# Attention values on 32-column tiles of the matrix array, and the latent keys and values on 64x32 tiles

## The chip, the cores and the metric

The kernel runs on one core of a Trainium2 chip. The metric is the device time of one execution in microseconds (us): 481.89 us as the median of three runs (481.75 to 482.86). Engines are named as the profile names them: PE is TensorE's matmul, PEld its weight load, DVE is VectorE, ACT is ScalarE, POOL is GpSimd, SP the engine that issues the DMAs.

## What is computed

Three residual layers follow each other, for 32 batch elements of 64 rows and width 256, all in fp32 but for the last layer:

```python
x = x + xattn(layernorm(x), ctx, ctx)   # 1601 context keys and 64 new ones, one head of 256
x = x + attn(layernorm(x))              # causal, 16 heads of 16, keys and values from a latent of 64
x = x + ffn(layernorm(x))               # 256 -> 1024 -> 256, weights in {-1,0,1}, activations in 8 bits
# xattn: softmax(q k^T / 16) v, with k = [ctx; x wk^T], v = [ctx; x wv^T], then wo
# attn:  c = x W_dkv^T; k = c W_uk^T; v = c W_uv^T
```

The keys and the values of the first layer are the same context tensor. It is read from memory twice, once with the width on the partitions (for the scores) and once with the keys on the partitions (for the values), and that is most of the kernel's traffic.

## The kernel before

Two batch elements make a pair, 128 rows; there are 16 pairs. Each stage of a pair is a small function, and each engine has its order of all stages of all pairs written out by hand (PE's in lines 759 to 834). The orders overlap about six pairs: in the middle, `step(t)` runs the scores of one pair beside the values of the one before, the latent attention of older pairs and the feed-forward layer of still older ones. Semaphores carry every dependence, and each engine takes its instructions in order.

PE's stages use the 128x128 array in several forms, which the profile prints as rows*columns:

- `scores` (L379): 128*32. The 64 rows of a batch element are two quarters of queries. For each, four groups of keys go to the four quarters of the columns (`quarter(g)`), 417 keys each.
- `sum_values` (L389): 128*64. Thirteen chunks of 128 keys for each pair (four calls: `values0` to `values2` with four chunks, `values3` with one). For each chunk one matmul for each batch element `b`: the weights are 64 columns of transposed probabilities, the moving tensor the chunk's 256 value columns, and the sum stays in bank 5, on the half of the partitions that belongs to `b`.
- `add_sums` (L471) and `gather_latent_max` (L604): 128*32. `gather_max` (L463): 32*128.
- `latent_scores` (L582, L590) and `latent_values` (L626, L631): 64*32.
- `latent_keys_values`: 64*128. The lower half of the rows holds the latent and makes the values (L560, 256 columns into bank 3), the upper half makes the keys (L562, twice 128 columns into bank 5). ACT copies both out (L1263, L1269).
- all projections and transposes (L360, L366, L372, L395, L534, L649, L704, L715): 128*128.

Each fp32 call shows in the profile as two weight loads and two matmuls; the 32 calls of L379 of one pair are 64 matmuls.

SP issues all data transfers in its own written order (lines 304 to 346): the loads of a pair's context wait until PE has done with the buffer's last content (`scores_mm0`, `values_mm0` and their like).

Of the kernel before, what the change touches and what calls it, by code (L numbers as in the profile page):

```python
# [11 lines left out]
P = 128  # L12
HALF = 64
QUARTER = 32
D = 256
# [22 lines left out]
def perceiver_kernel(nc, x, ctx_new, ctx_old, ctx_rows, ctx_tail, ctx_last, consts, wq, wk, wv, wo,  # L38
# [5 lines left out]
    with ExitStack() as ctx:  # L44
        def sb(name, shape, dt=F32):
            return ctx.enter_context(nc.sbuf_tensor(name, shape, dt))
# [8 lines left out]
        w_ukv_sb = sb("w_ukv_sb", [P, D])  # L55
# [33 lines left out]
        prob_t = sb("prob_t", [P, CHUNKS, 4, QUARTER])  # L89
# [6 lines left out]
        ckv_t, k2_t = sb("ckv_t", [P, P]), sb("k2_t", [P, DC, P])  # L96
# [30 lines left out]
        def bank(n):  # L127
            return PS[:, n * BANK:(n + 1) * BANK]
# [49 lines left out]
        def due(p, each=1):  # L178

            return each * (min(p, pairs - 1) + 1)  # L180

        def due_half(p, each):

            return each * (p // 2 + 1)
# [166 lines left out]
        def _(pe):  # L351
            def half(b):
                return slice(HALF * b, HALF * b + HALF)

            def quarter(i):
                return slice(QUARTER * i, QUARTER * i + QUARTER)
# [18 lines left out]
            def scores(p, b):  # L375
                for d in range(DC):
                    for i in (2 * b, 2 * b + 1):
                        for g in range(4):
                            mm = pe.matmul(bank(i)[quarter(g), 0:SLOTS], q_t[:, d, quarter(i)],  # L379
                                           ctx_t_sb[p % 2][b][:, g, d, :], start=(d == 0), stop=(d == DC - 1))  # L380
                mm.then_inc(s[f"scores_mm{b}"], 1)

            def sum_values(dst, p, n, start, stop):
                chunks = range(4 * n, min(4 * n + 4, CHUNKS))
                for c in chunks:
                    for b in range(2):
                        rows = mixed_sb[p % 2][b][:] if n == 3 else\
                            rows_end_sb[b][:, c - 8, :] if n == 2 else rows_sb[p % 2][b][:, c, :]
                        mm = pe.matmul(dst[half(b), 0:D], prob_t[:, c, 2 * b:2 * b + 2, :], rows, start=start and c == chunks[0],  # L389
                                       stop=stop and c == chunks[-1], skip_group_check=True)  # L390
                mm.then_inc(s[f"values_mm{n}"], 1)

# [56 lines left out]
            @each_pair  # L449
            def scores1(p):  # L450
                pe.wait_ge(s["k_made"], due(p))
                pe.wait_ge(s["q_made"], due(p))
                pe.wait_ge(s[f"ctx_t_in1{p % 2}"], due_half(p, 32))
                if p >= 6:
                    pe.wait_ge(s["y_scaled"], due(p - 6))
                scores(p, 1)
# [17 lines left out]
            @each_pair  # L474
            def values0(p):
                pe.wait_ge(s[f"rows_in0{p % 2}"], due_half(p, 32))
                sum_values(bank(5), p, 0, start=p in (1, 3, 12, 14), stop=p == 15)

            @each_pair
            def values1(p):  # L480
                if p >= 2:
                    pe.wait_ge(s["k2_t_made"], due(p - 2))
                pe.wait_ge(s[f"rows_in1{p % 2}"], due_half(p, 32))
                sum_values(bank(5), p, 1, start=p == 2, stop=p in (4, 5, 6, 7, 8, 9, 10, 11))

            @each_pair
            def values2(p):
                if p >= 2:
                    pe.wait_ge(s["k2_t_made"], due(p - 2))
                pe.wait_ge(s["rows_in2"], due(p, 32))  # L490
                sum_values(bank(5), p, 2, start=p in (0, 11, 13, 15), stop=p == 1)
# [54 lines left out]
            @each_pair  # L546
            def latent_keys_values(p):
                pe.wait_ge(s["ckv_made"], due(p))
                if 3 <= p < 15:
                    pe.wait_ge(s["hq_t_made"], due(p - 3))  # L550
                if 2 <= p < 9:
                    pe.wait_ge(s["gated1"], due(p - 2))
                if p == 10:
                    pe.wait_ge(s["gated1"], due(p - 2))
                if p >= 12:
                    pe.wait_ge(s["gated1"], due(p - 2))
                pe.wait_ge(s["o1_made"], due(p + 1))
                if p == 13:
                    pe.wait_ge(s["hidden_made0"], due(p - 2))
                pe.matmul(bank(3)[:, 0:D], ckv_t[half(0), :], w_ukv_sb[half(0), :], start=True, stop=True, skip_group_check=True)  # L560
                for e in range(DC):
                    mm = pe.matmul(bank(5)[:, e * P:(e + 1) * P], w_ukv_sb[half(1), e * P:(e + 1) * P], ckv_t[half(1), :],  # L562
                                   start=True, stop=True, skip_group_check=True)
                mm.then_inc(s["kv2_mm"], 1)

            @each_pair
# [161 lines left out]
            def step(t):  # L728
                scores1(t - 11)
                values2(t - 12)  # L730
                gather_max(t - 11)
                gather_latent_max(t - 14)
                values0(t - 12)
                values1(t - 12)
                add_sums(t - 11)
                turn_xq(t - 15)
                turn_xn1(t - 10)
                turn_xn2(t - 13)
                turn_hq(t - 16)
                turn_o1(t - 12)  # L740
                gate_1(t - 15)
                keys(t - 10)
                latents(t - 13)
                up_1(t - 15)
                gate_0(t - 15)
                cross_out(t - 12)
                latent_values(t - 14)
                latent_keys_values(t - 13)
                down(t - 16)
                new_values(t - 10)  # L750
                queries(t - 10)
                up_0(t - 15)
                latent_queries(t - 13)
                latent_out(t - 14)
                latent_scores(t - 13)
                values3(t - 11)
                scores0(t - 10)

            turn_xn1(0); keys(0); queries(0); scores0(0)
            scores1(0); gather_max(0); turn_xn1(1); new_values(0)  # L760
            keys(1); queries(1); new_values(1); add_sums(0)
            scores1(1); scores0(1); values2(0); values1(0)
            gather_max(1); values0(0); turn_xn1(2); values3(0)
            queries(2); keys(2); new_values(2); turn_o1(0)
            add_sums(1); scores1(2); cross_out(0); scores0(2)
            values0(1); gather_max(2); turn_xn2(0); values3(1)
            values1(1); turn_xn1(3); sum_gate_up(0); add_sums(2)
            values2(1); keys(3); turn_o1(1); latents(0)
            new_values(3); latent_queries(0); latent_keys_values(0); queries(3)
            values1(2); scores1(3); cross_out(1); latent_scores(0)  # L770
            scores0(3); values0(2); gather_max(3); gather_latent_max(0)
            values2(2); values3(2); turn_xn2(1); turn_xn1(4)
            turn_o1(2); add_sums(3); keys(4); latent_queries(1)
            latents(1); new_values(4); cross_out(2); queries(4)
            latent_keys_values(1); latent_values(0); scores1(4); latent_out(0)
            latent_scores(1); scores0(4); values0(3); gather_max(4)
            values2(3); gather_latent_max(1); values1(3); values3(3)
# [883 lines left out]
```

## Time and profile before

| what | value |
|---|---|
| timed, median of 3 | 481.89 us |
| the profiled execution's own time | 481.17 us |
| its span, first to last instruction | 478.8 us |
| PE busy | 430.0 us (90%), 6308 matmuls and as many weight loads |
| DVE, ACT, POOL busy | 314.3, 196.9, 192.2 us |
| data moved | 119.63 MB |

The span is what the trace covers; 2.4 us of the execution's own time lie around it. Time is counted on the trace from the span's start. A group of matmuls has the start of its first and the length until the modelled end of its last, which overlaps the next group; so the time that a group costs is read from start to start.

### The profile page before, as it was taken

To read this page: it belongs to the slowest core of one execution; us is meant where nothing else is said; L and a number is where in the kernel's file an instruction comes from. 1 tells how busy PE (TensorE), PEld (TensorE's weight loads), DVE (VectorE), ACT (ScalarE), POOL (GpSimd) and SP (SyncE) were. 2 spreads that over 40 slices of the span, in tenths; PEclk is the share of its full clock that TensorE was granted. 3 is DMA by queue.
4 is the path that set the end of the run, shared out by engine and by line. 5 is a ranking of instruction groups with operands and counts; after the bars stand their busy time and mean duration, and the time that the engine had idled before them with its cause. 6 is when DMAs were issued, how large, how long until landed. Compare 5 with 4: busy or idle time off the path is not lost.

```text
span 478.8 us, 15018 instructions
## 1 busy us (share of the span) xinstructions
PE 430.0 (90%) x6308; PEld 276.9 (58%) x6308; DVE 314.3 (66%) x635; ACT 196.9 (41%) x475; POOL 192.2 (40%) x300
## 2 busy tenths in 40 slices
PE   0769999999999999999999999998999999987752
PEld 0444475746575674857575756566575757665421
DVE  0122456467787667777787775685767788888862
ACT  2432231515362443526262635344352636354532
POOL 1302165152725435444435273244714442745321
PEclk9979999999999999999999999999999999998887
DMA  8999999995479795959599899798594532100000
GB/s 319 402 400 356 361 388 343 400 339 177 178 282 383 245 353 190 345 197 363 205 355 370 300 374 305 294 304 316 165 356 132 188 124 90 35 14 1 25 0 22
DMA packets 49297, 119.63 MB, mean 250 GB/s; under 512 B 4560, under 2 KB 31696, under 8 KB 48848
## 3 DMA queue, kind: packets, MB, share of 16 engines
q1 hardware_dynamic: 49232, 118.69, 69.7%
q8 instruction: 50, 0.82, 0.7%
q14 instruction: 15, 0.12, 0.1%
HBM read 116.57 MB, written 2.10 MB: 248 GB/s over the span
## 4 chain that ended last, share of the span: by engine, by line
PE 85%; DVE 4%; issue 4%; ACT 2%; POOL 2%; DMA 2%; SPq 1%; POOLq 0%; DVEq 0%; ACTq 0%
PE PS L379 20%; PE PS L389 19%; PE PS L366 10%; PE PS L372 9%; PE PS L395 6%; PE PS L590 3%; PE PS L715 3%; PE PS L360 2%; PE PS L626 2%; PE PS L631 2%; DMA x_ln<-in_x 2%; PE PS L534 2%; PE PS L560 1%; PE PS L704 1%; PE PS L582 1%
## 5 line engine op out<-in xcount | busy, mean ns | idle before, releaser
L379 PE MATMUL PS<-ctx_t_sb,q_t 128*32 128x417 f32 x1024 | 95.9, 515 | 4.3 <-issue 3.1
L194 POOL TENSOR_TENSOR k_heads<-k_t,consts_sb 128x512 f32<-128x512 f32 x32 | 34.2, 1080 | 92.4 <-ACT k_t L1263 92.4
L1236 ACT ACTIVATE prob<-PS,minus_max 128x417 f32<-128x417 f32 x64 | 38.0, 608 | 74.0 <-DVE minus_max L873 74.0
L379 PEld LDWEIGHTS PS<-ctx_t_sb,q_t 128*32 128x32 f32 x1024 | 32.7, 109 | 57.6 <-issue 56.1
L389 PE MATMUL PS<-rows_sb,prob_t 128*64 128x256 f32 x512 | 60.6, 383 | 0.0
L1419 POOL TENSOR_SCALAR var_eps<-mean_var 128x1 f32<-128x1 f32 x48 | 10.6, 221 | 115.9 <-DVE mean_var L841 115.9
L389 PEld LDWEIGHTS PS<-rows_sb,prob_t 128*64 128x64 f32 x512 | 34.9, 137 | 19.2 <-issue 3.1
L1305 ACT ACTIVATE hidden<-hidden,numbers 128x1024 f32<-128x1024 f32 x16 | 18.4, 1148 | 57.8 <-DVE numbers L1047 57.8
L1424 POOL TENSOR_SCALAR xn<-x,mean_var,rstd 128x256 f32<-128x256 f32 x32 | 39.9, 1246 | 2.2
L845 DVE STREAM_TRANSPOSE prob_t<-prob 128x1024 f32<-128x1024 f32 (+1 forms) x32 | 32.9, 1034 | 3.6 <-ACT prob L1236 2.5
L972 DVE RECIPROCAL o_t<-PS 128x256 f32<-128x256 f32 x16 | 28.1, 1755 | 10.7 <-PE PS L631 10.1
L1421 POOL TENSOR_TENSOR rstd<-var_eps,minus_half 128x1 f32<-128x1 f32 x48 | 30.5, 634 | 4.0
L389 PE MATMUL PS<-rows_end_sb,prob_t 128*64 128x256 f32 x256 | 31.1, 385 | 0.0
L867 DVE TENSOR_REDUCE max<-PS 128x2 f32<-128x834 f32 x16 | 16.4, 1026 | 18.0 <-PE PS L379 18.0
L389 PEld LDWEIGHTS PS<-rows_end_sb,prob_t 128*64 128x64 f32 x256 | 17.0, 136 | 13.7 <-issue 6.5
L360 PE MATMUL PS<-consts_sb,xn 128*128 128x128 f32 x64 | 11.9, 290 | 14.5 <-POOL xn L1424 14.5
L861 DVE TENSOR_REDUCE max<-PS 128x2 f32<-128x834 f32 x16 | 16.3, 1021 | 9.4 <-PE PS L379 9.4
L395 PE MATMUL PS<-w_up_q,xq_t 128*128 128x512 bf16 x64 | 19.6, 395 | 1.6 <-issue 1.1
L395 PE MATMUL PS<-w_gate_q,xq_t 128*128 128x512 bf16 x64 | 19.6, 408 | 0.9 <-ACT xq_t L1289 0.9
L715 PE MATMUL PS<-w_down_q,hq_t 128*128 128x256 bf16 x128 | 18.4, 291 | 2.3 <-ACT hq_t L1310 2.3
L1424 POOL TENSOR_SCALAR xn<-x_ln,mean_var,rstd 128x256 f32<-128x256 f32 x16 | 19.8, 1237 | 1.4
L366 PE MATMUL PS<-xn_t,wk_sb 128*128 128x128 f32 x128 | 19.4, 299 | 0.9 <-ACT xn_t L1210 0.9
(134 smaller groups left out, 895.8 us busy)
## 6 DMA issues: line engine op xcount, KB each, us to landing
rows_sb<-in_ctx_rows SPq DMA_DIRECT2D x64, 512.0 KB, 8.0
ctx_t_sb<-in_ctx_old SPq DMA_DIRECT2D x32, 834.0 KB, 9.0
ctx_t_sb<-in_ctx_new SPq DMA_DIRECT2D x32, 770.0 KB, 11.1
rows_end_sb<-in_ctx_rows SPq DMA_DIRECT2D x32, 512.0 KB, 6.1
x_ln<-in_x SPq DMA_DIRECT2D x16, 128.0 KB, 10.2
last_sb<-in_ctx_last SPq DMA_DIRECT2D x32, 64.0 KB, 8.9
mixed_sb<-in_ctx_tail SPq DMA_DIRECT2D x32, 64.0 KB, 6.0
x_res<-in_x SPq DMA_DIRECT2D x16, 128.0 KB, 7.5
```

The lines of the kernel that those rows point to most:

```text
L194: return eng.tensor_tensor(dst, src.rearrange("p (b k) -> p b k", b=2).unsqueeze(2).to_broadcast([P, 2, GH, HALF]), head_rows.unsqueeze(1) ...
L366: mm = pe.matmul(dst[:, e * P:(e + 1) * P], w[:, d, e * P:(e + 1) * P], src_t[:, d, :], start=(d == 0), stop=(d == DC - 1))
L372: mm = pe.matmul(dst, src_t[:, d, :], w[:, d, :], start=(d == 0), stop=(d == DC - 1))
L379: mm = pe.matmul(bank(i)[quarter(g), 0:SLOTS], q_t[:, d, quarter(i)], ctx_t_sb[p % 2][b][:, g, d, :], start=(d == 0), stop=(d == DC - 1))
L389: mm = pe.matmul(dst[half(b), 0:D], prob_t[:, c, 2 * b:2 * b + 2, :], rows, start=start and c == chunks[0], stop=stop and c == chunks[-1], ...
L395: mm = pe.matmul(dst, xq_t[:, d, :], w[:, d, n * BANK:(n + 1) * BANK], start=(d == 0), stop=(d == DC - 1))
L715: mm = pe.matmul(bank(2)[:, 0:D], hq_t[:, c, :], w_down_q[:, c, :], start=(c == 0), stop=(c == IC - 1))
L845: return dve.transpose(prob_t[:, lo:hi].rearrange("p c i q -> p i c q"), src)
L972: dve.reciprocal(out_t(), latent_out(P)).then_inc(s["rsum2_made"], 1)
L1236: ins = act.activation(prob[:, i, 1:1 + SLOTS], bank(i)[:, 0:SLOTS], ACT.Exp, bias=minus_max[:, i:i + 1], scale=1.0 / D ** 0.5, accum_out= ...
L1421: pool.tensor_tensor(rstd[n][:], var_eps[n][:], minus_half[:], ALU.pow).then_inc(s[f"rstd_made{n}"], 1)
L1424: pool.tensor_scalar(dst[:], src[:], mean_var[n][:, 0:1], rstd[n][:], ALU.subtract, ALU.mult)\
```

## The change

`sum_values` splits each batch element's matmul into its two quarters of queries: four matmuls with 32 columns of weights where two with 64 were, each streaming the same 256 value columns. `latent_keys_values` splits its matmuls into the four quarters of columns too, so that all are 64*32: four for the values, eight for the keys, instead of one and two. What is computed, where it lands, and the order of all stages stay. `scores1` has one more wait: from the third pair on for ACT's copy of the latent values of the pair three before.

```diff
             def sum_values(dst, p, n, start, stop):
                 chunks = range(4 * n, min(4 * n + 4, CHUNKS))
                 for c in chunks:
-                    for b in range(2):
+                    for i in range(4):
+                        b = i // 2
                         rows = ...
-                        mm = pe.matmul(dst[half(b), 0:D], prob_t[:, c, 2 * b:2 * b + 2, :], rows, start=start and c == chunks[0],
+                        mm = pe.matmul(dst[quarter(i), 0:D], prob_t[:, c, i, :], rows, start=start and c == chunks[0],
                                        stop=stop and c == chunks[-1], skip_group_check=True)
             def scores1(p):
                 pe.wait_ge(s["k_made"], due(p))
                 pe.wait_ge(s["q_made"], due(p))
+                if p >= 3:
+                    pe.wait_ge(s["v_heads_made"], due(p - 3))
             def latent_keys_values(p):
-                pe.matmul(bank(3)[:, 0:D], ckv_t[half(0), :], w_ukv_sb[half(0), :], start=True, stop=True, skip_group_check=True)
+                for i in range(4):
+                    pe.matmul(bank(3)[quarter(i), 0:D], ckv_t[half(0), quarter(i)], w_ukv_sb[half(0), :],
+                              start=True, stop=True, skip_group_check=True)
                 for e in range(DC):
-                    mm = pe.matmul(bank(5)[:, e * P:(e + 1) * P], w_ukv_sb[half(1), e * P:(e + 1) * P], ckv_t[half(1), :],
-                                   start=True, stop=True, skip_group_check=True)
+                    for i in range(4):
+                        mm = pe.matmul(bank(5)[quarter(i), e * P:(e + 1) * P], w_ukv_sb[half(1), e * P + QUARTER * i:e * P + QUARTER * (i + 1)],
+                                       ckv_t[half(1), :], start=True, stop=True, skip_group_check=True)
```

## Rows read from the trace of the kernel before

**Rows 1.** The page: PE's busy time; DMA busy in tenths, 40 slices.
```profile
PE 430.0 (90%) x6308; PEld 276.9 (58%) x6308; DVE 314.3 (66%) x635; ACT 196.9 (41%) x475; POOL 192.2 (40%) x300
DMA  8999999995479795959599899798594532100000
```
**Rows 2.** Waits of PE: total us, times, longest.
```profile
PE PS L379 <- issue: 3.1, 3, 1.2
...
PE PS L395 <- issue: 1.1, 1, 1.1
...
PE PS L560 <- issue: 0.5, 1, 0.5
```
**Rows 3.** One step of the middle by windows: length, busy (and count), clock, DMA share, GB/s.
```profile
205.28:230.86 25.58, 25.58 (x396) 16.79 (x395) 19.05 (x40) 11.54 (x29) 11.65 (x19) 1.00 0.80 281
```
**Rows 4.** Timeline of PE in that step: start, us, line, form, count.
```profile
205.28 5.81 PE L379 MATMUL PS<-ctx_t_sb,q_t 128*32 128x417 f32 x64
211.02 1.95 PE L389 MATMUL PS<-rows_end_sb,prob_t 128*64 128x256 f32 x16
212.90 0.40 PE L463 MATMUL PS<-max,consts_sb 32*128 32x4 f32 x8
213.23 0.33 PE L604 MATMUL PS<-smax,consts_sb 128*32 128x32 f32 x16
213.49 3.67 PE L389 MATMUL PS<-rows_sb,prob_t 128*64 128x256 f32 x32
217.10 0.24 PE L471 MATMUL PS<-prob,consts_sb 128*32 128x2 f32 x8
...
222.76 0.70 PE L631 MATMUL PS<-prob_t,one_block 64*32 64x128 f32 x30
223.39 0.48 PE L560 MATMUL PS<-w_ukv_sb,ckv_t 64*128 64x256 f32 x1
...
224.04 1.05 PE L715 MATMUL PS<-w_down_q,hq_t 128*128 128x256 bf16 x8
...
229.22 1.13 PE L590 MATMUL PS<-k_heads,q_t 64*32 64x128 f32 x64
230.28 0.65 PE L389 MATMUL PS<-mixed_sb,prob_t 128*64 128x256 f32 x4
230.86 5.81 PE L379 MATMUL PS<-ctx_t_sb,q_t 128*32 128x417 f32 x64
```
**Rows 5.** Timeline of PE: values beside values, and one half of the scores.
```profile
42.22 1.95 PE L389 MATMUL PS<-rows_end_sb,prob_t 128*64 128x256 f32 x16
44.00 1.90 PE L389 MATMUL PS<-rows_sb,prob_t 128*64 128x256 f32 x16
...
57.16 3.01 PE L379 MATMUL PS<-ctx_t_sb,q_t 128*32 128x417 f32 x32 [0.68 <-DVE x L918]
60.10 1.95 PE L389 MATMUL PS<-rows_sb,prob_t 128*64 128x256 f32 x16
```
**Rows 6.** Timeline of ACT at 95 us: a copy of the latent values.
```profile
94.89 0.37 ACT L1269 COPY v_heads<-PS 128x256 f32<-128x256 f32 x1 [1.67 <-PE PS L562]
```
**Rows 7.** Timeline of PE: scores of one call, cut in two.
```profile
96.07 1.60 PE L379 MATMUL PS<-ctx_t_sb,q_t 128*32 128x417 f32 x14
98.69 2.26 PE L379 MATMUL PS<-ctx_t_sb,q_t 128*32 128x417 f32 x18 [1.02 <-issue]
```
**Rows 8.** Windows from one such cut to the next, columns as in rows 3.
```profile
98.65:155.65 57.00, 55.77 (x870) 35.26 (x870) 42.81 (x90) 21.45 (x56) 27.21 (x42) 1.00 0.77 269
155.65:172.22 16.57, 16.03 (x248) 10.91 (x248) 11.18 (x26) 8.25 (x22) 4.92 (x7) 1.00 0.81 287
172.22:286.55 114.33, 113.50 (x1732) 74.22 (x1731) 85.34 (x172) 49.83 (x124) 54.39 (x85) 1.00 0.85 301
```
**Rows 9.** DMA queues: packets, MB, share of 16 engines; that of the instructions.
```profile
q8 instruction: 50, 0.82, 0.7%
```
**Rows 10.** Window of 5 us ahead of the first cut, columns as in rows 3.
```profile
92.60:97.60 5.00, 5.00 (x128) 3.36 (x127) 1.64 (x2) 3.32 (x7) 1.70 (x2) 1.00 1.03 389
```

## The prediction

> **What bounds the kernel now.** I read the page first: PE is busy 90% of the span, the next engine 66% [rows 1]. Then the windows of one step in the middle: PE is busy in all of its 25.58 us, at the full clock (granted 1.00, the 2.4 GHz level), and the DMA engines in 80% of it [rows 3]. Then PE's waits: behind the start and ahead of the tail hardly any is for another engine; 4.7 us are called "issue", for which no semaphore stands (3.1 + 1.1 + 0.5, five times) [rows 2]. So between some 36 and 425 us a microsecond less on PE is a microsecond less in total. I took the rest from PE's timeline, from start to start [rows 4, 5].
>
> **Pace and switches.** Sixteen value matmuls cost 1.88 us (211.02 to 212.90), 32 cost 3.61 (213.49 to 217.10) [rows 4]: 16 more cost 1.73, so two halves side by side take 0.216 us and a block 0.15 us beyond that. With the same form behind it, a block of 16 costs 1.78 (42.22 to 44.00) [rows 5]: 0.05 is the entry (the first weights are not hidden), 0.10 the exit, and neither appears between blocks of one form. Scores: 64 cost 5.74 [rows 4], 32 cost 2.94 (57.16 to 60.10) [rows 5], so four quarters of 417 columns take 0.350 us, and the overhead is 0.14: a smaller entry, 0.02 to 0.03, and an exit of 0.11 with a form change behind. The rate of the columns is the same in both forms: 0.350/417 and 0.216/256 are 0.84 ns each. The change is thus no saving inside the blocks: twice the matmuls, twice as many side by side, same 0.216 us. What it saves is changes of form.
>
> **Values, blocks' edges.** I counted PE's written order. Before, 13 scores blocks stand ahead of values: 13 x (0.11 + 0.05) = 2.1 us. Sixteen `gather_latent_max` or `add_sums` stand ahead of values; their exit is not separately seen, I take 0.09 (nearest: the 0.10 of values; bounds 0 and 0.10): 16 x 0.14 = 2.2. Behind values stand 8 scores, 8 x (0.10 + 0.02) = 1.0, and 16 of the two small stages, 16 x (0.10 + 0.03) = 2.1. These 53 changes vanish. Nineteen entries from another form stay and get 0.026 cheaper, 0.5 us; 24 exits stay and may get 0.014 dearer, as scores' exit is, -0.3. Together 7.6 us; with the bounds of the small exits 6.2 to 7.8.
>
> **Values, the pace.** It rests on four quarters running 256 columns like 417. Bounds: 0.216 us (scores' rate) and 0.243 us if each round shows its weight load. The latter is what 64*32 does: 64 matmuls in 1.06 us (229.22 to 230.28) [rows 4], eight side by side, less an exit of 0.09 is 0.133 us a round of 128 columns, 0.027 above the rate of the scores. I take 0.216, because 128*32 is exactly the form of the scores; the other end costs 416 rounds x 0.027 = 11.2 us. Issue is no bound: 54 ns for each matmul are wanted, and L590 issues one each 17 ns.
>
> The Trainium skill, "TensorE: Matmul & The Clock Gate", section "Back-to-back issue gap", knows a sequencer bound of about 62 ns for each matmul with hardware decode off. By that, as an estimate, the values would cost 8 ns x 1664 = 13 us more; L590's 17 ns in this trace [rows 4] exclude it.
>
> **Latent keys and values.** Now 0.65 us (223.39 to 224.04) [rows 4]: an entry of about 0.11 (128 columns of weights against 64 and 0.05), two passes of 0.216, an exit of 0.10. After: the halves of the rows work side by side; the keys' eight matmuls of 128 columns in two passes are four rounds of 0.133, so 0.53, plus entry 0.03 and exit 0.09. Bounds: 0.43 if the loads hide, 0.96 if keys follow values. I take 0.53: 16 x 0.10 dearer, -1.6 us. But in 9 places it follows `latent_values`, now of the same form: 9 x (0.09 + 0.11) = 1.8; in 2 it precedes it, 0.25; the other 7 entries are 0.08 cheaper, 0.6. Net 1.0 saved (bounds 2.6 saved, 5.9 lost).
>
> Sum of the edges: **8.6 us**, some 0.65 of each 25.58 us step.
>
> **The added wait.** Queued behind it are the second half of the scores and all of PE. ACT's copy is 8 to 10 us old in the steps; the tightest place is the fourth pair's: copy ends 95.26 [rows 6], scores start 96.07 [rows 7]. With PE ahead of it faster by 0.2 us, 0.6 are left. Cost nothing; if ACT's neighbours were late, under 1 us once. The orders of the other queues and the DMAs issued do not change; loads are released earlier by as much as PE runs earlier.
>
> **What the instructions cost.** The five "issue" waits lie inside blocks: 14 scores, 1.02 us of nothing, 18 scores [rows 7]. No semaphore stands there. From cut to cut PE has executed 870 + 870, 248 + 248 and 1732 + 1731 matmuls and loads [rows 8]. That is 7, 2 and 14 times 248. And 50 packets of instructions, 16.4 KB each, come over the DMA engines [rows 9], one for each 252 of PE's 12,616 matmuls and loads. So PE's program arrives in blocks of about 250, and PE stands still where it has run one up before the next has come. Ahead of the first cut 255 went in 5.0 us with the DMA engines full (share 1.03) [rows 10], and 1.02 were lost: the next block takes about 6 us there.
>
> The change adds 832 x 2 instructions for the values and 288 x 2 for the latents, 2240, 18% more: 59 packets. In the step 932 instead of 791 in 24.9 us: a block lasts 6.6 us on average instead of 8.0, against a need of 6. It is uneven: `latent_values` (192) with the latent keys and values (48 instead of 12) and `down` (16) make 256 instructions in 2.8 us. A block that is just these is 3.2 us short; cut in the middle, two blocks are each 0.5 us short. Mean about 1.8 us a step, now 0.6 (4.7 over eight steps). DMA is that full in nine or ten steps of the 16 (nines up to slice 28) [rows 1], and not in every one of these is this stretch inside the full part; I take 6 steps' worth of the difference for sure, 1.2 x 6 = 7.2 us. Bounds: 0.9 (stalls grow only with the count) and 14 (2.0 in each of ten steps, less what there is).
>
> **Sum** against the profiled execution: 481.2 - 8.6 + 7.2 = 479.8 us. It lay 0.7 below the median of the runs shown, so 479.8 is 0.4% below that median.
>
> **Rivals.**
> (a) The fetch of instructions stays about as it is (+0.9): 473.5 us. For it: most of the 16 fast stretches pass without a cut now. Against: the counts between the cuts [rows 8], which tie them to the number of instructions.
> (b) The fetch grows to its upper bound, +14: 486.6 us, slower. Place: the stretch of latent values, keys and `down`, and the values behind `gather_latent_max` in full DMA. It decides from the point where a step loses 0.9 us more than now, since a step gains 0.65 over 13 steps and only ten or so lose. For it: a block is as short as the need. Against: a PE that stands releases loads later, so DMA is emptier when it asks.
> (c) Four quarters do not hide their weight loads: +11.2, less short blocks as values get slower, say +4: 481.2 - 8.6 + 11.2 + 4 = 487.8. For it: 64*32 shows its loads. Against: 128*32 with 417 columns does not. The Trainium skill has a rule of that kind ("TensorE: Matmul & The Clock Gate", "Measured speedup vs the span model"): weight loads overlap running matmuls only where the row group differs, which 128-row tiles never do. The rows of the scores above speak against it.
> (d) The exit and entry are not of the form but of each block, so nothing is saved: 481.2 + 7 = 488. Against it: 42.22 to 44.00 has no exit [rows 5].
>
> **Chances.** Forecast with its own range of 476 to 484: 0.55. (a) 0.20, (b) 0.15, (c) 0.05, (d) 0.05. A measurement of this kernel tells 0.3% (1.45 us) from no change: faster is below 480.4, slower above 483.3. Of the forecast's 0.55 I give 0.30 to faster, 0.19 to the same, 0.06 to slower. Faster 0.30 + 0.20 = 0.50; same 0.19; slower 0.06 + 0.25 = 0.31. Range 472 to 486.7: the low end takes in (a) with the latents' bound, the high end (b), and leaves out (c), (d) and the edges.
>
> **What would show it.** Values: 16 of them become 32, from start to start 1.73 to 1.75 us between scores and `gather_latent_max`, and scores to values 5.61 instead of 5.74. If it is 1.94, (c). The latents' block: 0.62 with 24 matmuls, and L631 to L560 0.10 shorter. Issue waits: 10 to 14 of them with 12 us in place of 5 with 4.7, at multiples of about 250 instructions, most behind L626. If they stay at 5 us, (a); at 18, (b). Packets of queue 8: 59. If PE waits for ACT's copy ahead of `scores1`, or for a context load, I overlooked a cover. The step without a cut should be 24.9 us.

## The result, and the profile after

The changed kernel takes 486.46 us against 482.37 us of the kernel before in the same comparison, 20 runs of each; the ratio is 1.008 with a 95% interval of 1.006 to 1.010. It is slower by 0.8%, where I had forecast faster. The profiled execution took 486.42 us, its span is 484.6 us: 5.8 us more than the 478.8 us of before.

The page of the changed kernel, its engines and its queue of instructions:

```profile
PE 427.5 (88%) x7428; PEld 278.4 (57%) x7428; DVE 314.6 (65%) x635; ACT 197.5 (41%) x475; POOL 192.1 (40%) x300
...
q8 instruction: 59, 0.97, 0.8%
```

Its waits of PE, columns as in [rows 2]:

```profile
PE PS L390 <- issue: 4.5, 3, 2.6
...
PE PS L379 <- issue: 2.4, 2, 2.0
...
PE PS L396 <- issue: 2.1, 1, 2.1
...
PE PS L372 <- issue: 1.1, 1, 1.1
PE PS L564 <- issue: 1.1, 1, 1.1
PE PS L637 <- issue: 1.0, 1, 1.0
PE PS L568 <- issue: 1.0, 1, 1.0
PE PS L379 <- DMA ctx_t_sb<-in_ctx_new: 0.6, 1, 0.6
PE PS L390 <- DMA mixed_sb<-in_ctx_tail: 0.5, 1, 0.5
PE PS L596 <- issue: 0.2, 1, 0.2
```

PE has 1120 more matmuls and as many more weight loads and is nevertheless busy 2.5 us less [rows 1]. But it waits on "issue", for which no semaphore stands, 11 times with 13.4 us in place of 5 times with 4.7 [rows 2]. The packets of instructions are 59, were 50 [rows 9]. Waits for two loads, 1.1 us, are new.

The longest of the stops in the timeline of PE, columns as in [rows 4]:

```profile
319.60 0.80 PE L632 MATMUL PS<-prob_t,v_heads 64*32 64x64 f32 x60
...
320.26 0.70 PE L637 MATMUL PS<-prob_t,one_block 64*32 64x128 f32 x30
320.89 1.93 PE L390 MATMUL PS<-rows_sb,prob_t 128*32 128x256 f32 x30
325.44 0.59 PE L390 MATMUL PS<-rows_sb,prob_t 128*32 128x256 f32 x1 [2.62 <-issue]
```

The DMA queues of the changed kernel (packets, MB, share of 16 engines), first from 316.5 to 323.1 us, then from 323.2 to 324.2 us:

```profile
q1 hardware_dynamic: 927, 2.08, 98.2%
...
q1 hardware_dynamic: 109, 0.39, 97.4%
q8 instruction: 1, 0.02, 6.1%
```

Windows of the stop and of what follows it, the granted clock third from the right:

```profile
322.80:325.40 2.60, 0.02 (x3) 0.00 (x0) 0.42 (x1) 0.00 (x0) 0.82 (x2) 0.90 0.70 275
324.90:331.70 6.80, 6.26 (x34) 5.21 (x34) 1.58 (x7) 1.65 (x3) 2.02 (x3) 0.50 0.64 223
331.70:339.00 7.30, 7.30 (x70) 5.75 (x69) 4.36 (x6) 4.22 (x12) 2.72 (x3) 1.00 0.44 158
```

This is how such a stop is read. A block of values is cut inside, 30 matmuls and then the rest. PE had just run the latent values and the denominators, 96 matmuls and as many loads in some 1.3 us. For 6.6 us, with the DMA engines 98% taken by the loads, no packet of instructions came; one came at 323.2 and took 1.0 us; 1.25 us behind its end PE went on. Behind the stop PE has the half clock (granted 0.50, the 1.2 GHz level) for 6.8 us; before had no such stretch between 35.3 and 434.7 us.

What the change saves is in the same trace. A step that no stop cuts, its window columns as in [rows 3]:

```profile
229.14:254.35 25.21, 25.21 (x468) 17.07 (x464) 19.05 (x40) 11.64 (x29) 11.59 (x19) 1.00 0.83 285
```

It takes 25.21 us against 25.58 [rows 3]. Another step without a stop takes 24.95:

```profile
123.10:148.05 24.95, 24.95 (x469) 16.58 (x464) 20.59 (x42) 11.64 (x29) 13.57 (x20) 1.00 0.69 261
```

### The profile page after: what moved, and what is told of

Read it like the earlier page. It is cut to its first block, busy times and chain, and to the rows that moved or that the text cites. A ratio compares the mean times of both kernels' runs of the same rounds, so it can differ in the third digit from the quotient of the medians.

```text
span 484.6 us, 17261 instructions
## 1 busy us (share of the span) xinstructions
PE 427.5 (88%) x7428; PEld 278.4 (57%) x7428; DVE 314.6 (65%) x635; ACT 197.5 (41%) x475; POOL 192.1 (40%) x300
## 4 chain that ended last, share of the span: by engine, by line
PE 79%; DMA 6%; issue 5%; DVE 3%; SPq 2%; ACT 2%; POOL 1%; POOLq 0%; DVEq 0%; ACTq 0%
PE PS L379 18%; PE PS L390 17%; PE PS L366 10%; PE PS L372 9%; PE PS L396 6%; PE PS L596 3%; DMA ctx_t_sb<-in_ctx_new 3%; PE PS L360 3%; PE PS L632 2%; PE PS L721 2%; PE PS L637 2%; PE PS L537 2%; DMA mixed_sb<-in_ctx_tail 2%; DMA x_ln<-in_x 1%; PE PS L710 1%
## 5 line engine op out<-in xcount | busy, mean ns | idle before, releaser
L379 PEld LDWEIGHTS PS<-ctx_t_sb,q_t 128*32 128x32 f32 x1024 | 35.2, 110 | 54.4 <-issue 50.8
L390 PE MATMUL PS<-rows_sb,prob_t 128*32 128x256 f32 x1024 | 61.0, 380 | 2.6 <-issue 2.6
L390 PEld LDWEIGHTS PS<-rows_sb,prob_t 128*32 128x32 f32 x1024 | 32.5, 110 | 23.1 <-issue 5.2
L390 PE MATMUL PS<-rows_end_sb,prob_t 128*32 128x256 f32 x512 | 32.4, 380 | 0.6 <-issue 0.6
L873 DVE TENSOR_REDUCE max<-PS 128x2 f32<-128x834 f32 x16 | 16.4, 1026 | 18.4 <-PE PS L379 18.4
L390 PEld LDWEIGHTS PS<-rows_end_sb,prob_t 128*32 128x32 f32 x512 | 17.4, 110 | 12.8 <-issue 4.0
L867 DVE TENSOR_REDUCE max<-PS 128x2 f32<-128x834 f32 x16 | 16.4, 1022 | 11.9 <-PE PS L379 11.9
L396 PE MATMUL PS<-w_up_q,xq_t 128*128 128x512 bf16 x64 | 19.6, 395 | 2.4 <-issue 2.1
L372 PE MATMUL PS<-wv_sb,xn_t 128*128 128x256 f32 x64 | 17.6, 400 | 3.5 <-ACT prob L1242 2.4
L396 PE MATMUL PS<-w_gate_q,xq_t 128*128 128x512 bf16 x64 | 19.8, 410 | 0.9 <-ACT xq_t L1295 0.9
L366 PE MATMUL PS<-xn_t,wk_sb 128*128 128x128 f32 x128 | 19.4, 299 | 0.9 <-ACT xn_t L1216 0.9
## 6 DMA issues: line engine op xcount, KB each, us to landing
x_ln<-in_x SPq DMA_DIRECT2D x16, 128.0 KB, 11.2
```

What stands on the lines that cost most here:

```text
L366: mm = pe.matmul(dst[:, e * P:(e + 1) * P], w[:, d, e * P:(e + 1) * P], src_t[:, d, :], start=(d == 0), stop=(d == DC - 1))
L372: mm = pe.matmul(dst, src_t[:, d, :], w[:, d, :], start=(d == 0), stop=(d == DC - 1))
L390: mm = pe.matmul(dst[quarter(i), 0:D], prob_t[:, c, i, :], rows, start=start and c == chunks[0], stop=stop and c == chunks[-1], skip_group ...
L396: mm = pe.matmul(dst, xq_t[:, d, :], w[:, d, n * BANK:(n + 1) * BANK], start=(d == 0), stop=(d == DC - 1))
```

## The experiments

**Theory T.** PE's program comes in blocks through the DMA engines that are busy with the loads; the edges save what was forecast, and later blocks take back more. Rivals: R1, the quarters of the values are slow in themselves; R2, the latents' block and the added wait cost what is lost; later C, the length of the program alone decides; L, the kernel before merely lay well; and F, a finer T (below). In the tables "stops" is the sum of PE's waits on issue in one profiled execution, without what every kernel has of them in the start and the tail (1.3 us at `gather_latent_max`, L610, and 0.2 us each at the gate, L396).

### One half of the change each, and light loads

Values alone (the first hunk of the diff), latents and added wait alone (the other two), and both kernels with short loads. The short loads bring a quarter of each context from the third pair on; the kernels leave out the rest, and the later pairs compute on what earlier loads left in the buffers:

```
+                if p >= 2:
+                    for g in (2, 3):
+                        sp.dma_start(dst[:, g, :, 0:OLD // 4], ctx_new[2 * p + b, :, 0:2, 0:OLD // 4])\
+                            .then_inc(s[f"ctx_t_in{b}{p % 2}"], 16)
+                    return
...
+                    if p >= 2:
+                        dst = rows_sb[p % 2][b][:, 4 * n:4 * n + 1, :] if n < 2 else rows_end_sb[b][:, 0:1, :]
+                        sp.dma_start(dst, ctx_rows[2 * p + b, :, 4 * n:4 * n + 1, :])\
+                            .then_inc(s[f"rows_in{n}{p % 2}" if n < 2 else "rows_in2"], 16)
+                        continue
```

> The kernel before with the values alone on quarters (latents as before, no added wait): 1888 of the 2240 added TensorE instructions. Theory T: TensorE's own program comes in blocks of some 250 instructions through the same DMA engines as the loads, and a longer program stops at more block ends; it expects 9 to 11 stops of TensorE on issue with 10 to 13 us in all (before: 5 with 4.7), the edges' saving of about 6 us beside them, and so 480 to 487 us with before at 482, slower or the same. Rival R1 (the quarters of the values are slow in themselves, since two tiles fall 0.2 us behind the other two): the same time, but the loss stands in the values' blocks, over 2 us for 16 matmuls at most steps, and the stops on issue stay near 5 us. Rival R2 (latents and the added wait cost what was lost): this kernel is faster than before by about 6 us, 476.

> The kernel before with the latents' block on quarters and the added wait of scores1 on v_heads_made, the values as before: 352 added TensorE instructions. Theory T: stops on issue a little up or down from 4.7 us as the block ends fall elsewhere (2.5 to 9 us), the block itself no shorter than 0.1 us a step, the wait never last; 481 to 485 us. R1: 481 to 482. R2 (latents and wait cost what was lost): 486 to 488, with TensorE waiting on the copy of v_heads ahead of scores1.

> The kernel before with the loads of the contexts cut to a quarter from the third pair on (the later pairs compute on what earlier loads left in the buffers), so that the DMA engines are mostly idle; instructions of TensorE as before. Theory T: block ends still fall where they fell, but TensorE no longer stops there, so the stops on issue sink from 4.7 us to under 1.5; about 476 to 478 us if TensorE alone sets the pace. Rivals R1 and R2 say nothing on the stops; any time down to 470.

> The changed kernel with the same shortened loads as e3_light_before. Theory T: its stops on issue sink from 13.2 us to under 2, the half-clock stretch behind the 2.6 us stop goes as well, and it is FASTER than e3_light_before by 4 to 7 us (470 to 473), since the edges' saving is left alone. R1 and R2 (the loss is in TensorE's own order of work): it stays slower than e3_light_before by about 4 us, as with the full loads.

| kernel | median us | ratio to before, 95% | stops us, longest |
|---|---|---|---|
| e1, values alone | 480.04 | 0.9926 (0.9898 to 0.9954) | 11.4, 2.5 |
| e2, latents and wait alone | 499.34 | 1.0347 (1.0302 to 1.0392) | 14.9, 5.0 |
| e3, before, light loads | 474.16 | 0.9831 (0.9799 to 0.9864) | 0 |
| e4, changed, light loads | 463.93 | 0.9622 (0.9593 to 0.9652) | 0 |

Before stood at 482.39 us beside them. (My expectations for e1 and e2 count the halves of the change wrongly, as 1888 and 352. The values bring 52 more matmuls and as many loads for each of 16 pairs, 1664 instructions, and the latents 18 and 18, 576; the profiles of e1 and e2 have 832 and 288 more weight loads than the 6308 of before. Together these are the 2240.)

The light pair is the clearest result: with the loads short, the changed kernel is **faster than before by 10.2 us**, not slower by 4. R1 is out, and so is every reason in PE's own order of work. One step each, windows of e3, then of e4:

```profile
225.29:250.87 25.58, 25.48 (x394) 16.82 (x394) 19.05 (x40) 11.55 (x29) 11.64 (x19) 1.00 0.30 81
```

```profile
222.82:247.76 24.94, 24.84 (x467) 16.58 (x464) 19.05 (x40) 11.64 (x29) 11.61 (x19) 1.00 0.32 84
```

The pace of before does not change with light loads, 25.58 us, so the stops alone go. The changed kernel needs 24.94 (one of its steps took 25.66, with no wait of PE in it): the edges save 0.64 us a step. Both light kernels are faster than the expectations had them (476 to 478 and 470 to 473), and their difference of 10.2 us is over the expected 4 to 7. Busy DMA engines cost before 482.4 - 474.2 = 8.2 us and the changed kernel 486.5 - 463.9 = 22.5 us. The packets of instructions are late, not long: from the trace, between 100 and 400 us, I took the time from PE's entry into a block of 256 records (matmuls, weight loads, waits) to the next packet of instructions. Its mean is 2.5 us in before and 2.8 in the changed kernel (up to 7.8), 0.5 and 0.3 in e3 and e4. That the request goes out at the entry is my reading; that the packets come later under load is not. The packets also stand right ahead of the stops' ends: in the 14 profiles of the table further below, all under full load, PE has 105 waits on issue between 60 and 400 us, and 103 of them end 1.2 to 1.7 us behind the end of a packet; the other two are of 0.2 us at the gate.

e1 and e2 surprised me. Values alone, with 1664 of the 2240 new instructions, is faster than before although its profile shows 11.4 us of stops (that execution took 485.1 us, 5 more than the median). Latents alone, 576 instructions and not one wait of PE for `v_heads` ahead of `scores1`, is slower by 17 us. T as I had it, stops in proportion to the instructions, expected 481 to 485 for it. R2 had no wait to point at either, and a step without a cut is 0.21 us shorter than before (25.37 us from 205.44 to 230.81 in e6 below, the same kernel shifted). What e2 shows is three stops of 2.9, 4.1 and 5.0 us. Its timeline of PE at the two longest:

```profile
324.20 0.68 PE L636 MATMUL PS<-prob_t,one_block 64*32 64x128 f32 x29
328.96 0.42 PE L636 MATMUL PS<-prob_t,one_block 64*32 64x128 f32 x1 [4.07 <-issue]
...
363.77 0.43 PE L567 MATMUL PS<-ckv_t,w_ukv_sb 64*32 64x128 f32 x8
369.24 0.37 PE L654 MATMUL PS<-ident,xq 128*128 128x128 bf16 x2 [5.04 <-issue]
```

Behind the first of them, by windows, the clock is half of full again:

```profile
328.00:334.80 6.80, 5.84 (x36) 3.64 (x37) 3.76 (x9) 0.27 (x1) 0.56 (x2) 0.50 0.17 41
```

Both stand at the end of the run latent values, denominators, latents. So where the blocks end had to be tried.

### Where the blocks end

Empty PE instructions at the program's start, where PE waits for its first operands, move every block's end and leave matmuls, waits and DMAs alone:

```
+            for _ in range(128):        # 96, 64, 48 or 32 in others
+                pe.nop(nofuse=True).then_inc(s['pad'], 1)
             turn_xn1(0); keys(0); queries(0); scores0(0)
```

> The changed kernel with 128 empty TensorE instructions at the program's very start, where TensorE waits for the first loads anyway; every matmul, wait and DMA is the same. Theory T (TensorE stops at fixed counts of its own instructions, every 256, when the block that follows comes late from busy DMA engines; what a program pays depends on which work those counts fall in, more than on how many there are): all the block ends move 128 instructions earlier in the work, the stops come at other places, and my tally over the trace of after puts them at some 4 to 8 us more; 489 to 496 us. Rival C (the length of the program alone counts): 486, with the same stops. R1, R2 (order of work): 486.

> The kernel of e2_latents (499.3 us) with 96 empty TensorE instructions at the start. Theory T: the three stops of 2.9, 4.1 and 5.0 us, which fell where a block of 256 is used up in 4 us or less, give way to smaller ones; the stops sink from some 15 us to 6 to 10, and two or three stretches of half clock behind them go too: 482 to 491 us. Rival C (length), and R2 (the latents' quarters and the wait are what costs): 499, unchanged.

> The kernel of e1_values (480.0 us) with 32 empty TensorE instructions at the start. Theory T: the stops move; by my tally a little better than without, 0 to 3 us less: 476 to 481 us. Rival C: 480, unchanged.

> The kernel before with 2228 empty TensorE instructions spread over the scores (17 or 18 ahead of each group of 16 score matmuls), as many as the change adds, all work as before. Rival C (length of the program alone): 8 to 9 more blocks and 9 us more of stops, 489 to 493 us. Theory T: the number of block ends grows by 9, each with its chance of a late block, and the average block is used up 15% sooner; 483 to 493 us, with the stops at multiples of 256 counted with the empty ones. If empty instructions cost nothing and blocks play no part: 482.

> The kernel before with 32 empty TensorE instructions at the start (32 of them fit into the time in which TensorE waits for its first operands). Theory L (before pays little, 4.7 us of stops, since its counts of 256 happen to fall well; another position costs it as much as the changed kernel pays): 482 to 492 us, stops up to 13 us. Theory T as the traces so far bear it (before is used up more slowly, so that few blocks come late at any position): stops of 3 to 6 us, 480 to 484 us.

> The kernel before with 64 empty TensorE instructions at the start, a quarter of a block. Theory L: 482 to 492 us, other than at 32. Theory T: stops of 3 to 6 us, 480 to 484 us.

> The changed kernel with 32 empty TensorE instructions at the start. If position alone decides what the changed kernel pays, its stops of 13.2 us turn into something between 5 and 15 us, and its 486.5 us into 474 to 488. If its length decides, the stops stay between 12 and 15 us: 484 to 488 us (483 where no half clock follows a stop). From the 463.9 us of e4_light_after and 5 us of stops the best case would be 471.

> The changed kernel with 64 empty TensorE instructions at the start. Position alone: 474 to 488 us, other than at 32; length: stops of 12 to 15 us, 484 to 488 us.

> Values alone on quarters, 64 empty instructions at the start. Hypothesis F (the latents make the long stops): no stop over 2.5 us, stops of 5 to 11 us in all, 475 to 481 us, faster than before as at 0 and 32. If length alone or chance decided: stops of 10 us and more, single ones over 3 us, 480 to 488 us.

> Values alone on quarters, 48 empty instructions at the start: F: 475 to 481 us, no stop over 2.5 us. If length or chance: 480 to 488 us.

> Latents alone on quarters with the added wait, 64 empty instructions at the start. F: at least one stop of 3 us or more, ahead of a line of the latents, the latent values or the denominators or of the lines right behind them, 8 to 16 us in all: 486 to 497 us. If e2 was chance at one position: 480 to 486 us, no stop over 2.5 us.

| kernel, empty instructions | median us | ratio to before, 95% | stops us, longest |
|---|---|---|---|
| before, 0 | 482.37 | 1 | 4.7, 1.2 |
| before, 32 (e9) | 485.95 | 1.0065 (1.0035 to 1.0095) | 9.3, 1.8 |
| before, 64 (e10) | 485.83 | 1.0057 (1.0027 to 1.0087) | 7.2, 2.5 |
| changed, 0 | 486.46 | 1.0080 (1.0061 to 1.0098) | 13.4, 2.6 |
| changed, 32 (e11) | 484.68 | 1.0027 (0.9996 to 1.0058) | 8.9, 3.7 |
| changed, 64 (e12) | 491.19 | 1.0171 (1.0132 to 1.0211) | 13.3, 4.8 |
| changed, 128 (e5) | 491.45 | 1.0179 (1.0148 to 1.0209) | 13.3, 2.5 |
| values alone, 0 (e1) | 480.04 | 0.9926 (0.9898 to 0.9954) | 11.4, 2.5 |
| values alone, 32 (e7) | 476.55 | 0.9872 (0.9848 to 0.9896) | 5.6, 1.3 |
| values alone, 48 (e14) | 477.37 | 0.9887 (0.9855 to 0.9918) | 6.7, 1.4 |
| values alone, 64 (e13) | 482.44 | 0.9972 (0.9947 to 0.9998) | 9.3, 2.6 |
| latents alone, 0 (e2) | 499.34 | 1.0347 (1.0302 to 1.0392) | 14.9, 5.0 |
| latents alone, 64 (e15) | 487.49 | 1.0084 (1.0058 to 1.0111) | 7.9, 2.6 |
| latents alone, 96 (e6) | 485.37 | 1.0058 (1.0040 to 1.0076) | 6.7, 2.3 |

**Position counts, and for every kernel.** 96 empty instructions take 14 us from latents alone; its long stops are gone. 32 take 3.5 us from values alone, and 32 or 64 cost before 3.5 to 4 us by the medians. Of each profile the stops lie at a spacing of whole multiples of 256 records. Rival C (length alone, nothing moves) is out. L, which I had put as "another position costs before as much as the changed kernel pays", is half right: before does lie well at 0, but at its worst it has 9.3 us of stops against 13. T's 3 to 6 us of stops and 480 to 484 us for before at 32 and 64 missed, and the 491.2 us of e12 lie above both of its ranges (474 to 488 and 484 to 488). Over the positions tried, the medians average 484.7 us for before, 479.1 for values alone, 490.7 for latents alone and 488.4 for the changed kernel, their stops 7.1, 8.3, 9.8 and 12.2 us. Two to four positions of 256 rank the kernels and no more.

**e5 missed in its reason.** 491.45 us is inside the expected 489 to 496, but its stops are 13.3 us, as without the shift. The 128 instructions were not free: they take 20.5 us, and the first scores start at 25.30 us instead of 18.60. Without these 6.7 us it would be 484.8; the stops moved, no stretch of half clock followed, and my tally of 4 to 8 us more was wrong.

```profile
PE PS L360 <- issue: 20.5, 1, 20.5
```

With 32, 48 or 64 the first scores start no later than 19.4 us; with 96 (e6) 1.1 us later than in e2.

**e8 says nothing on length.** It took 789.6 us, 307 more than before: its empty instructions start 0.15 us apart, so that 17 of them outlast the matmuls of their group, and PE has half of the clock for some 370 us of the run.

```profile
PE PS L381 <- issue: 176.0, 128, 3.3
```

**Hypothesis F: the latents make a quick run.** From the traces I took the shortest time in which 256 consecutive matmuls and loads start, between 45 and 400 us, at each position: 3.7 to 4.1 us in before, 2.8 to 4.5 with values alone, 2.2 to 2.5 with latents alone, 2.2 in the changed kernel. The run is read in the timeline of e4, where nothing stops it:

```profile
239.33 0.80 PE L642 MATMUL PS<-prob_t,v_heads 64*32 64x64 f32 x60
...
239.99 0.69 PE L647 MATMUL PS<-prob_t,one_block 64*32 64x128 f32 x29
...
240.70 0.43 PE L578 MATMUL PS<-ckv_t,w_ukv_sb 64*32 64x128 f32 x8
241.06 1.05 PE L731 MATMUL PS<-w_down_q,hq_t 128*128 128x256 bf16 x8
```

From 239.33 to 241.06, in 1.73 us, PE takes 120 matmuls and 120 loads; the form is one throughout, so nothing holds them up. Before, the same stretch was 102 matmuls and as many loads in 1.94 us (222.10 to 224.04). A block that is nearly this run is used up in 2.2 us, and its successor needs, as an estimate, 2.8 (the mean delay above) + 1.0 (the packet) + 1.25. All six stops over 2.7 us (5.0, 4.1, 2.9; 3.7; 4.8, 3.3) fell in e2, e11 and e12, three of the seven profiles with the latents on quarters; in the seven without, none is over 2.6. But e8, outside these fourteen, has one of 3.2 us ahead of `down` with the latents as before, so a long stop doesn't need the quarters. The expectations under F, though, were met only in part: e14 yes (477.4, longest 1.4); e13 no (482.4 us, outside 475 to 481, no faster than before beyond 0.3%, and one stop of 2.6 at `turn_hq`, over the 2.5); e15 has its longest stop where F put it,

```profile
PE PS L567 <- issue: 2.6, 1, 2.6
```

in the latents, and 487.5 us, but 2.6 us is short of the 3 I wrote, and 7.9 us just under the 8. So F is borne out as a tendency over 14 profiles, not shown for one stop at one place. Moving the latents' block away from the latent values in an otherwise unchanged order wasn't tried, since the buffers it writes forbid it there.

**The best version.** Values alone with 32 empty instructions ahead, 476.55 us, beats both kernels: 0.987 of before. With 48 it is 477.4, with 64 482.4: a part of the gain is in the values (they save 0.43 us a step, 25.15 us in e7 against 25.58), the rest is luck of position, which a later edit anywhere ahead in PE's program will change.

## Why the prediction was wrong

- **Edges, 8.6 us saved, 0.65 a step, 24.9 us for a step without a cut: right.** e4 shows 24.94, e1 and e7 give 25.15 for the values alone and e6 25.37 for the latents, 0.43 + 0.21. In all, the light pair's medians differ by 10.2 us and the spans by 8.7; 7.1 of these lie between the scores of the second pair and those of the last (342.9 us in e3, 335.8 in e4), the rest in the tail, where e3 has 23 us at half clock and e4 13. So that the spans come out at the forecast 8.6 is in part luck. The parts in e4: scores to values 5.60 (222.82 to 228.42; forecast 5.61), 64 values 3.45 for 3.61. Of the 16 values that become 32 I forecast 1.73 to 1.75, e4 has 1.84. Behind them stands `gather_max` in 32*128, another form, so their exit of 0.10 stays; I had left it out of this figure, not out of the sum.
- **Pace: right.** Quarters of 256 columns run like those of 417. Rival (c) is out: weight loads of 128-row tiles stay hidden. The changed values would have been dearer with them shown, and the 3.45 us for 64, 0.216 a round, deny it. The price that the prediction gave for it was too high: 1.06 us less an exit of 0.09 over eight rounds is 0.121 a round, not 0.133, which makes 416 x 0.014 = 5.8 us, not 11.2, and the four rounds of the latents 0.49, not 0.53. The rule on row groups that the prediction drew from the Trainium skill stands in "TensorE: Matmul & The Clock Gate", section "The mechanism"; the same 3.45 us speak against it.
- **Latents: cheaper than forecast in the block** (1.73 for 1.94 with the latent values, 0.21 a step), **and the dearest part of the change in the kernel.**
- **The added wait: right, nothing.** In no run does PE wait for `v_heads` ahead of the scores; the one wait for it, 0.5 to 0.6 us, is ahead of `turn_hq` in the tail and stands in before as well.
- **The step that failed: "What the instructions cost", +7.2 us.** The mechanism was right down to the 59 packets, and the quick stretch of latent values, latents and `down` was named. The count of stops, 11 for "10 to 14", and their 13.4 us for 12 are near. But what it was to price, full loads against light, grew from 8.2 to 22.5 us: 14.3 us, twice the term. It was sized as the waits alone, and three things were left out. First, a stop costs more than the wait shown, in part because that counts from the modelled end of the matmul before. Group of matmuls by group, start against start, the eleven stops put the changed kernel 18.1 us behind e4, and the five of before put it 6.9 us behind e3: 11.2 us more, where the waits say 8.7. (In [rows 7] the starts at the cut are 2.62 us apart, the pace of 14 matmuls is 1.23 of it, and 1.4 stand for a wait of 1.02.) Second, the half clock behind a long stop: between 325.4 and 332.4 us the changed kernel falls another 3.4 us behind e4. Third, two loads that came late, 1.5 us start against start. On the other side, before waits 1.1 us for DVE's `xq` at 327 us, some 1.6 start against start, and neither e3 nor the changed kernel does:

```profile
326.97 0.27 PE L649 MATMUL PS<-ident,xq 128*128 128x128 bf16 x2 [1.11 <-DVE xq L1003]
```

The sum: -8.7 (spans of the light pair) + 11.2 + 3.4 + 1.5 - 1.6 = 5.8, the difference of the spans. Smaller items cancel in it: the 0.27 us by which the step from 229.14 is longer than in e4, which I can't place, the 0.7 of e4's odd step, and the starts.

- **The bounds.** The upper end of the term, 14, sum 486.6, was rival (b), at 0.15; the kernel came out at 486.46. I took the stops of one execution as a mean over positions. They were the lowest of three: at 32 and 64, before has 9.3 and 7.2 us. The steps' gain and the term's spread were of one size, so the sign was open, and a chance of 0.50 for faster was too much.
- **What I had not thought to ask** is which half brings the stops. By the positions tried, instructions per us in the quick run weigh more than the total: 1664 of the 2240 new instructions, spread over the slow values, do little harm; 576 in the run of the latents do most of it.

## What to carry to other kernels

Where PE is the bound and the DMA engines are full, count the instructions in the quickest stretch, not in the program: small tiles pay where each matmul is long, and not where 256 instructions pass in less time than a block takes to come. Look at the queue of the instructions and at waits on issue that cut a block of equal matmuls: a packet that ends 1.2 to 1.7 us ahead of the restart tells this apart from a wait of the data flow. And time a version at two or three positions (some empty instructions ahead) before believing a difference under 1%; here one and the same kernel moved by 0.7% to 2.9%.

## What the hardware showed that was not expected

- **The program of PE comes during the run**, in packets of 0.97 MB/59 = 16.4 KB, one for 256 records of the trace. The Trainium skill ("Trainium Architecture — The Big Picture", "The software stack") has instructions of 64 bytes, which makes 16.4 KB 256 of them; the trace agrees.
- **A late packet costs more than its delay on the engine.** From the end of the packet at 324.2 to the next matmul 1.25 us go by. Of the twelve stops of 2.4 us and more in those 14 profiles nine have a stretch of half clock at or right behind them, all those over 2.6 us among these; one such stretch (e7, 144.0 us) follows a stop of only 1.3.
- **Empty instructions that signal start 0.15 us apart** (e8, and e5, where 128 take 20.5 us), against 0.01 us for matmuls of 64 columns, of which 60 start in 0.58 us in e4.
- **The runs of one kernel spread wider where it stops**: e4 463.5 to 465.6 (4 runs), before 479.8 to 486.0 (20), e11 480.1 to 489.4 us (12). The spread doesn't follow the sum of the stops: e12, with 13.3 us of them, has 487.9 to 492.3 (6).
